# Gate logits from the already turned rows and from attention, with centred and projection-folded gate weights

**Trace summary.** How to read it: one execution, slowest core, us unless ns; L and a number is a source line. 1 busy time by engine, 2 the same in 40 slices (tenths; PEclk the granted TensorE clock), 3 DMA queues, 4 the chain that set the end, 5 groups by cost and what they waited for, 6 DMA issues and landing times. The chain is left out here.

```text
span 3441.0 us, 72804 instructions
## 1 busy us (share of the span) xinstructions
PE 3236.5 (94%) x27400; PEld 2045.2 (59%) x27400; DVE 2232.4 (65%) x3804; ACT 1337.0 (39%) x2231; POOL 882.6 (26%) x1350
## 2 busy tenths in 40 slices
PE   4999999999999999999999999999999948999998
PEld 3666666666666666666666666666666635555554
DVE  4656565656565666666565656565656577777776
ACT  2443434343434343444434343434343435222221
POOL 1111111212121212121111111111212132676776
PEclk9999999999999999999999999999999969999999
DMA  4212122222222122212121212122222113338222
GB/s 152 83 64 100 68 95 72 92 80 84 89 74 100 70 93 73 99 64 100 64 100 64 100 64 100 68 95 73 91 83 81 65 44 125 102 100 288 81 66 65
DMA packets 148615, 306.78 MB, mean 89 GB/s; under 512 B 37628, under 2 KB 38396, under 8 KB 146144
## 3 DMA queue, kind: packets, MB, share of 16 engines
q1 hardware_dynamic: 109152, 253.68, 21.1%
q0 software_dynamic: 39424, 52.57, 4.9%
HBM read 213.45 MB, written 178.96 MB: 114 GB/s over the span
## 5 line engine op out<-in xcount | busy, mean ns | idle before, releaser
L367 PE MATMUL turn_ps<-wT_hi,qkv_hi_sb 128*128 128x384 f16 x1536 | 502.9, 327 | 1.2 <-DVE wT_lo L712 1.2
L368 PE MATMUL turn_ps<-wT_lo,qkv_hi_sb 128*128 128x384 f16 x1536 | 501.9, 327 | 0.0
L369 PE MATMUL turn_ps<-wT_hi,qkv_lo_sb 128*128 128x384 f16 x1536 | 501.8, 327 | 0.0
L693 DVE TENSOR_TENSOR x_lo<-x_raw_sb,x_hi 128x768 fp32r<-128x768 f32 x144 | 137.8, 958 | 466.0 <-ACT x_hi L567 466.0
L903 POOL TENSOR_TENSOR scores<-scores,row_max 128x768 f32<-128x768 f32 x48 | 91.8, 1913 | 1270.1 <-DVE row_max L781 1270.1
L367 PE MATMUL wide_ps<-tok_hi_sb,x_hi 128*128 128x512 f32 x864 | 356.6, 413 | 16.1 <-DVE x_lo L693 16.1
L369 PE MATMUL wide_ps<-tok_hi_sb,x_lo 128*128 128x512 f32 x864 | 342.6, 397 | 0.0
L368 PE MATMUL wide_ps<-tok_lo_sb,x_hi 128*128 128x512 f32 x864 | 342.4, 396 | 0.0
L588 ACT ACTIVATE kT_sb<-turn_ps,qkv_b_sb,down_sb 64x384 f32<-64x384 f32 x384 | 256.0, 667 | 122.6 <-PE turn_ps L369 120.1
L1298 PE MATMUL prod<-w_hi_sb,xT_hi 128*128 128x512 f16 x704 | 267.6, 380 | 0.2 <-DVE xT_lo L1250 0.2
L1299 PE MATMUL prod<-w_lo_sb,xT_hi 128*128 128x512 f16 x704 | 267.6, 380 | 0.0
(11 more groups left out here) (200 smaller groups left out, 6438.0 us busy)
## 6 DMA issues: line engine op xcount, KB each, us to landing
x_raw_sb<-in_patches SPq DMA_DIRECT2D x144, 384.0 KB, 4.8
token_rows<-xf_sb SPq DMA_DIRECT2D x48, 774.0 KB, 4.5
token_rows<-resid_sb SPq DMA_DIRECT2D x48, 768.0 KB, 3.7
out_rows<-resid_sb SPq DMA_DIRECT2D x48, 768.0 KB, 3.6
shift_scratch<-bd SPq DMA_DIRECT2D x48, 384.0 KB, 2.3
bd<-shift_scratch SPq DMA_DIRECT2D x192, 96.0 KB, 2.1
piece<-in_expert_pieces SPq DMA_DIRECT2D x48, 341.5 KB, 3.2
w_raw_sb<-in_expert_wT SPq DMA_DIRECT2D x16, 1024.0 KB, 6.6
```

Of the source, the lines that this page charges most:

```text
L367: pe.matmul(out, a_hi, b_hi, start=first, stop=False)
L368: pe.matmul(out, a_hi, b_lo, start=False, stop=False)
L369: return pe.matmul(out, a_lo, b_hi, start=False, stop=last)
L693: dve.tensor_sub(x_lo[:, t, :], x_raw[:, t, :], x_hi[:, t, :].bitcast(F32)).then_inc(s["x_los"], 1)
```

**Timings so far.**

| what | value |
|---|---|
| time, median of 3 | 3440.02 us (3439.6 to 3442.33) |
| profiled execution | 3442.78 us, span 3441.0 us |
| TensorE busy | 3236.5 us (94%) |
| VectorE, ScalarE, GpSimd busy | 2232.4, 1337.0, 882.6 us |
| loop, 200 to 2600 us: TensorE busy, clock | 2323.5 of 2400 us, 1.00 |
| one step: `turn_xf` starts, the next product starts | 992.33, 993.69 us |
| one step: gate matmuls start, the content scores after them start | 997.07, 998.37 us |
| preparation: ScalarE's first split of the token weights starts | 26.63 us |
| preparation: last run of beta products on TensorE | 30.12 us, for 1.50 us |
| first token product of the loop | 49.20 us |
| last group: row statistics done, gate transposes start | 2779.3, 2790.42 us |

**Task.**

```python
h = patches(x) @ tok_w.T + tok_b                       # 32 images x 576 positions, D = 512
r = layernorm(h)                                       # input of the attention block
wn = layernorm(r) * ln_gamma + ln_beta                 # its own norm
attn_vec = rel_attention(wn @ Wqkv.T, Wr, biases)      # over the 32 images, 8 heads
h = h + (r + attn_vec @ Wo)
# ffn: 16 experts, the row is normalised first
xf = layernorm(h)
logits = xf @ switch_w.T + switch_b                    # the gate
probs = softmax(logits); routes = argmax(probs)        # capacity 1.2 * N / E, then expert matmul
out = where(keep, expert(xf, routes), xf) * max(probs)
h = h + out
```

**Modification.** The gate's input is `layernorm(resid + attn @ Wo)`. With gate weights whose mean over D is subtracted (`gate_centred`) the row's mean drops out. The logits become the sum of two products, each scaled per row afterwards: `u` (already turned as `wT`) with the centred weights, and `attnT` with the weights folded through the output projection, `Wo` times `gate_centred`. `turn_xf`, `xf_turned` and `xf_lo` go. The preparation turns the output weights, centres the gate weights, and folds them. In the loop the gate of group i is now multiplied in step i, the first part after `project(i, (0, 1))`, the second after `project(i, (2,))`. Each product is written for four positions of 32 rows into four different 32-partition stretches of the result, so that one transpose by VectorE brings all logits back. GpSimd works out the row scales.

```diff
-QKV, OUT, GATE, ATTN, BETA = range(5)
+QKV, OUT, GATE, FOLD, ATTN, BETA = range(6)
+PEAKS, POWERS = BETA + 1, ATTN + 1
 # prepare, ScalarE
+            for c in range(DC):
+                act.wait_ge(out_mm, c + 1)
+                act.activation(out_turned[:, c, :], out_ps[:, c % 2, :], ACT.Copy).then_inc(out_turns, 1)
             act.wait_ge(tok_in, 16)
             for c in range(KC):
                 act.activation(sb["tok_hi"][:, c, :], tok_raw[:, c, :], ACT.Copy).then_inc(his, 1)
 # prepare, VectorE
+            dve.wait_ge(mean_mm, 1)
+            dve.scalar_tensor_tensor(out=gate_centred[:], in0=peak_ps[:, 0, P:P + EXPERTS].unsqueeze(1).broadcast_to([P, DC, EXPERTS]),
+                                     scalar=-1.0 / D, in1=gate_raw[:], op0=ALU.mult, op1=ALU.add).then_inc(mean_taken, 1)
...
+            gate_pair(0, gate_centred[:], GATE)
+            dve.wait_ge(fold_mm, 1)
+            gate_pair(1, fold_ps.rearrange("p (c e) -> p c e", c=DC), FOLD)
 # prepare, TensorE
+            for c in range(DC):
+                last = pe.matmul(peak_ps[:, 0, P:P + EXPERTS], sb["ones"][:], gate_raw[:, c, :], start=c == 0, stop=c == DC - 1)
+            last.then_inc(mean_mm, 1)
...
+            pe.wait_ge(out_in, 16)
+            for c in range(DC):
+                wait(pe, out_turns, c - 1)
+                for e in range(DC):
+                    last = pe.transpose(out_ps[:, c % 2, e * P:(e + 1) * P], out_raw[:, e, c * P:(c + 1) * P], sb["ident"][:])
+                last.then_inc(out_mm, 1)
...
+            for e in range(DC):
+                for c in range(DC):
+                    last = pe.matmul(fold_ps[:, e * EXPERTS:(e + 1) * EXPERTS], out_turned[:, c, e * P:(e + 1) * P], gate_centred[:, c, :],
+                                     start=c == 0, stop=c == DC - 1)
+            last.then_inc(fold_mm, 1)
 # tower, TensorE
-            def turn_xf(g, last_group):
...
-            def gate(g):
-
-                pe.wait_ge(s["xfT_los"], DC * g + DC)
-                pe.wait_ge(s["h2_ready"], TPG * g + TPG)
+        gate_ps = bd_ps[:, :, 0:TPG * IMAGES]
+            def gate(g, part):
+
+                x_hi, x_lo = ((wT_hi, wT_lo), (attnT_hi, attnT_lo))[part]
                 for c in range(DC):
-                    for half in (attnT_hi, attnT_lo):
-                        last = pe.matmul(wide_ps[0:2 * EXPERTS, 1, 0:GTOK], sb["gate_w"][:, c, :, :].rearrange("p a e -> p (a e)"),
-                                         half[:, c, :], start=c == 0 and half is attnT_hi, stop=c == DC - 1 and half is attnT_lo)
-                last.then_inc(s["gate_mm"], 1)
+                    for half in (x_hi, x_lo):
+                        for q in range(QUADS):
+                            rows = slice(q * IMAGES, (q + 1) * IMAGES)
+                            last = pe.matmul(gate_ps[rows, part, :], sb["gate_w"][:, part, c, :, :].rearrange("p a e -> p (a e)"),
+                                             half[:, c, :].rearrange("p (t k) -> p t k", t=TPG)[:, :, rows],
+                                             start=c == 0 and half is x_hi, stop=c == DC - 1 and half is x_lo)
+                if part == 1:
+                    last.then_inc(s["gate_mm"], 1)
 # position_scores, TensorE
-                                    (s["attn_los"], DC * g)], pe_passed)
+                                    (s["logits_read"], g)], pe_passed)
 # values, TensorE
-                    elif t == 1:
-                        wait(pe, s["logits_read"], g)
-                    else:
+                    elif t == 2:
 # step, TensorE
-                if not first:
-                    turn_xf(i - 1, False)
                 values(i, (0,))
                 content_scores(i, 0)
-                if not first:
-                    gate(i - 1)
                 content_scores(i, 1)
...
                 project(i, last, (0, 1))
+                gate(i, 0)
                 if not last:
                     turn_u(i + 1, False)
                 project(i, last, (2,))
+                gate(i, 1)
 # tower, ScalarE: xf_turned is gone; VectorE: xf_lo is gone
+            def take_logits(g):
+
+                dve.wait_ge(s["gate_mm"], g + 1)
+                wait(dve, s["logits_added"], 2 * g)
+                dve.transpose(halves[:], gate_ps.rearrange("p w (t b) -> p w t b", t=TPG)).then_inc(s["logits_read"], 1)
 
             def gate_logits(g):
 
-                dve.wait_ge(s["gate_mm"], g + 1)
-                for q in range(QUADS):
-                    rows = slice(q * IMAGES, (q + 1) * IMAGES)
-                    ins = dve.transpose(halves[rows, :].rearrange("p (t b) -> p t b", t=TPG),
-                                        wide_ps[0:2 * EXPERTS, 1, 0:GTOK].rearrange("p (t b) -> p t b", t=TPG)[:, :, rows])
-                ins.then_inc(s["logits_read"], 1)
                 dve.wait_ge(s["logits_read"], g + 1)
...
+                dve.wait_ge(s["gate_scaled"], g + 1)
+                dve.tensor_tensor(halves[:], halves[:], gate_scale[:].unsqueeze(3).broadcast_to([P, 2, TPG, 2 * EXPERTS]), ALU.mult
+                                  ).then_inc(s["logits_scaled"], 1)
+                dve.wait_ge(s["logits_scaled"], g + 1)
+                dve.reduce_sum(logits[:], halves[:].rearrange("p w t (a e) -> p t e w a", a=2), AX.XY).then_inc(s["logits_added"], 1)
 # step, VectorE: take_logits(i - 1) comes first, ahead of piece_peak(i)
 # tower, GpSimd: two more operations in coefficients2, and after residual(i)
+            def spreads(g):
+
+                pool.wait_ge(s["coef_work"], 10 * g + 10)
+                wait(pool, s["gate_scaled"], g)
+                pool.tensor_tensor(spread[:, 0, :], work[:, 1, :], scale[:, 1, :], ALU.mult).then_inc(s["spread_work"], 1)
...
```

More of the change, by code:

```diff
@@ L94, in prepare @@
         gamma_peak = buf("gamma_peak", [P, DC])
[L95 to L99, removed]
+        row_peak = buf("row_peak", [P, PEAKS])
+        top_peak = buf("top_peak", [PEAKS, 1])
+        peak_diag = buf("peak_diag", [PEAKS, PEAKS])
+        peak = buf("peak", [P, PEAKS])
+        exponent = buf("exponent", [P, 2, POWERS], I32)
+        gate_centred = buf("gate_centred", [P, DC, EXPERTS])
+        out_turned = buf("out_turned", [P, DC, D])
         gamma_up = buf("gamma_up", [P, DC])
@@ L103, in prepare @@
         peak_ps = ctx.enter_context(nc.psum_tensor("peak_ps", [P, 2, D], F32))
+        out_ps = ctx.enter_context(nc.psum_tensor("out_ps", [P, 2, D], F32))
+        fold_ps = peak_ps[:, 0, 2 * P:2 * P + DC * EXPERTS]
         tok_in, out_in, small_in, wr_in = (sem(f"{n}_in") for n in ("tok", "out", "small", "wr"))
@@ L107, in prepare @@
         peaked, topped, peaks_mm, scaling = (sem(n) for n in ("peaked", "topped", "peaks_mm", "scaling"))
+        mean_mm, mean_taken, out_mm, out_turns, fold_mm = (
+            sem(n) for n in ("mean_mm", "mean_taken", "out_turn_mm", "out_turns", "fold_mm"))
         beta_summed, projected, rk_ready, gap_ready, gap_mm, prep_done, zeroed = (
@@ L136, in _ @@
                 act.activation(sb["tok_hi"][:, c, :], tok_raw[:, c, :], ACT.Copy).then_inc(his, 1)
-            act.wait_ge(scaling, 11)
+            act.wait_ge(scaling, 12)
             for c in range(DC):
@@ L158, in magnitude @@
                 return dve.tensor_reduce(out, x, axis=AX.X, op=ALU.max, apply_absolute_value=True).then_inc(peaked, 1)
-            magnitude(row_peak[:, GATE:GATE + 1], gate_raw[:].rearrange("p c e -> p (c e)"))
+            dve.wait_ge(mean_mm, 1)
+            dve.scalar_tensor_tensor(out=gate_centred[:], in0=peak_ps[:, 0, P:P + EXPERTS].unsqueeze(1).broadcast_to([P, DC, EXPERTS]),
+                                     scalar=-1.0 / D, in1=gate_raw[:], op0=ALU.mult, op1=ALU.add).then_inc(mean_taken, 1)
+            dve.wait_ge(mean_taken, 1)
+            magnitude(row_peak[:, GATE:GATE + 1], gate_centred[:].rearrange("p c e -> p (c e)"))
             magnitude(row_peak[:, BETA:BETA + 1], beta[:])
+            dve.memset(row_peak[:, FOLD:FOLD + 1], 0.0)
             for c in range(DC):
@@ L189, in _ @@
             dve.wait_ge(peaks_mm, 1)
-            dve.reduce_max(top_peak[:], peak_ps[0:5, 0, 0:P], AX.X).then_inc(topped, 1)
+            dve.reduce_max(top_peak[:], peak_ps[0:PEAKS, 0, 0:P], AX.X).then_inc(topped, 1)
             dve.wait_ge(topped, 1)
-            dve.tensor_scalar(peak_diag[:], sb["ident"][0:5, 0:5], top_peak[:], None, ALU.mult).then_inc(topped, 1)
+            dve.tensor_scalar(peak_diag[:], sb["ident"][0:PEAKS, 0:PEAKS], top_peak[:], None, ALU.mult).then_inc(topped, 1)
             dve.wait_ge(peaks_mm, 2)
-            link(dve.tensor_copy(peak[:], peak_ps[:, 1, 0:5]))
+            link(dve.tensor_copy(peak[:], peak_ps[:, 1, 0:PEAKS]))
+            link(dve.tensor_tensor(peak[:, FOLD:FOLD + 1], peak[:, OUT:OUT + 1], peak[:, GATE:GATE + 1], ALU.mult))
             link(dve.scalar_tensor_tensor(out=peak[:, ATTN:ATTN + 1], in0=peak[:, ATTN:ATTN + 1], scalar=peak[:, BETA:BETA + 1],
```

(115 more changed lines are left out.)

**Outcome.** The kernel now needs 2.8% less time.

The changed kernel takes 3345.42 us (median of 4 runs, 3341.48 to 3346.16) against 3440.58 us, a ratio of 0.972 with the interval 0.970 to 0.974: 95 us faster. The forecast was 3348 us. The profiled execution took 3341.48 us, its span is 3339.7 us.

The account below looks back on a forecast made before the run. The prediction took TensorE to bound the main loop. Its terms, 3440 - 99 (loop) - 6 (loop end) + 9 (preparation), gave 3344 us; it said 3348 us, range 3318 to 3392 us.

Parts of the forecast that it names:

- TensorE sets the pace; freed work counts in full: Main loop: TensorE bounds the chip, standing still in only three places; net 2.1 us a step, 99 us over 47 steps.
- 3.7 us are freed per step: TensorE, each of 47 steps: twelve turns 1.36 us, eight gate matmuls 1.30 us, two waits 0.46 and 0.56 us go.
- 64 gate matmuls at 17 ns, 1.1 us a step: TensorE in the loop: 64 added gate matmuls of 96 columns, priced like the position scores, cost 1.1 us a step.
- The wait before attention grows by 0.5 us: TensorE before attention: shifted scores' return holds VectorE's score sum, 3.2 us earlier against TensorE's 3.7; 0.5 us becomes waiting.
- Preparation +9 us: Before the loop: ScalarE turns output weights before splitting token weights; with turns, copies and folding, 9 us more.
- 6 us at the end of the loop: End of the loop: turning, splitting and gate leave the chain to the last logits, 6 us off.
- The other side: Gate matmuls expose weight loads, 4.5 us a step against 3.7 freed; about 3481 us; slower by over 0.2%: chance 0.04.

**Why the prediction was right in its sum, and where a term was mis-sized.**

**What made the kernel faster.** The main cause is the layout of the gate: four positions side by side instead of one stretch of 32 partitions. Put into the old kernel alone it gave 87 of the 95 us (3355.0 us); with the layout alone undone the changed kernel took 3428.2 us, 83 us more. Not turning the normalised rows, with the folded and centred weights that make this possible, gave 14 us by itself (3442.3 to 3428.2 us) and 8 to 10 us on top of the layout, where the two ratios to the kernel before, 0.9745 and 0.9721, have intervals that just overlap.

The turns and the stand ahead of them are 1.99 us of TensorE's time a step, but next to the new layout nearly all of it is paid back: the gate costs 1.26 us instead of 0.34 us (64 matmuls in two runs among full-width ones, where the layout alone has 32 among other narrow ones), and the wait before attention is 1.26 us instead of 0.55 us. That leaves 0.36 us a step; measured are 0.33 us (54.65 to 54.32 us). Set against the kernel with the layout alone, the loop is 15 us shorter, the preparation 9.9 us longer, and the way to the expert stage 5.7 us shorter.

**The forecast and its sum.** The terms added up to 3344 us, 3348 us was said without a reason for the difference, and 3345.4 us was measured. The freed time and the cost of the gate were each put 0.2 us a step too low, which cancels, and the saving at the end of the loop was put 2.5 us too low. That the sum is nearer than its terms is luck.

**TensorE sets the pace; freed work counts in full: right.** A step took 56.43 us before and 54.32 us after, 2.11 us less where 2.1 us were forecast. The loop gave 98.5 us where 99 us were forecast.

**3.7 us are freed per step: about right, counted a little short.** The forecast took the turns (1.36 us), the gate (1.30 us) and the two stands that the profile prints, 0.46 and 0.56 us. Read by distances, 3.9 us were freed. From the end of the keys' product to the values it was 1.99 us before (991.70 to 993.69 us), and nothing stands there after. From the end of the first tile of values to the second it was 3.48 us before and 1.57 us after. The end of a product is its start plus 0.162 us (384 columns) or 0.216 us (512 columns). TensorE in a step before, then in a step after:

```profile
991.54 0.33 PE L369 MATMUL turn_ps<-wT_hi,qkv_lo_sb 128*128 128x384 f16 x1
993.69 0.38 PE L367 MATMUL wide_ps<-qkv_hi_sb,wT_hi 128*128 128x512 f16 x1
996.07 0.38 PE L369 MATMUL wide_ps<-qkv_hi_sb,wT_lo 128*128 128x512 f16 x1
999.76 0.39 PE L367 MATMUL wide_ps<-qkv_hi_sb,wT_hi 128*128 128x512 f16 x1 [0.56 <-DVE halves L726]
```

```profile
974.61 0.38 PE L413 MATMUL wide_ps<-qkv_hi_sb,wT_lo 128*128 128x512 f16 x1
976.39 0.39 PE L411 MATMUL wide_ps<-qkv_hi_sb,wT_hi 128*128 128x512 f16 x1
```

The forecast did not say which part of the change takes the stands away. The layout alone took away the one for the logits (24.1 us in 43 steps) and left the one ahead of the turns as it was (19.7 us in 43).

**64 gate matmuls at 17 ns, 1.1 us a step: the step that failed in its mechanism.** The forecast priced them one by one, by the position scores, whose 48 instructions take 17 ns each. Measured: 10.6 ns each, 0.68 us in all, and 0.26 to 0.32 us more each time that a run of narrow matmuls stands among full-width ones. The sum, 1.26 us, is near the forecast by luck. With both products issued in one run the kernel took 3327.7 us, 18 us less, with the same 64 matmuls; between the content scores, narrow too, 32 of them cost 0.34 us and nothing more at their ends. The Trainium skill, "TensorEngine Tiling (Array Packing)", section "Key Properties", says that changing the tiling mode drains TensorE. The traces agree with that in kind: 0.09 us pass ahead of the first narrow matmul and 0.10 to 0.22 us behind the last, and among narrow neighbours nothing does. That the time is a drain was not isolated.

**The wait before attention grows by 0.5 us: right.** It went from 0.76 to 1.26 us, because VectorE's score sum was no longer held by the gate but by the shifted scores, which come back from DRAM (VectorE stood 110.4 us for them in 44 steps). Taking the position scores before the third patch split sent them out earlier and took the wait away: the changed kernel then took 3280.4 us, 65 us less, where the wait itself is 1.26 us x 47 = 59 us; on the old kernel the same swap gave 24 us and left the wait at 0.76 us. So the limit is one that the change uncovered. It also hides what not turning the rows is worth. If the swap gave the same 24 us with the layout alone, that kernel would be at about 3331 us, an estimate (3355.0 - 24), against the 3280.4 us with both; this pair was not run.

**Preparation +9 us: right.** +9.4 us. With the split of the token weights put ahead of the copies of the turned output weights the first token product started 4.5 us earlier, in one execution; so about half of the growth is the order on ScalarE, as the forecast had it.

**6 us at the end of the loop: under-sized.** From the last row statistics to the expert stage 17.40 us became 8.91 us, 8.5 us. In the kernel before TensorE mostly stood in that stretch (6.24 of 17.40 us busy), and its granted clock was 0.55 on average, near the lower level of 1.2 GHz. The eight old gate matmuls followed each other in 0.32 us where the loop has 0.163 us, so from the first of them to VectorE's transposes it took 2.78 us instead of 1.50 us (997.07 to 998.57 us in the loop); from the first turn to the last split it took 3.95 us instead of 3.42 us. The forecast took the pieces at the loop's length. These two readings are 1.8 us of the 2.5 us it was short; the rest is open, and no run isolated the clock. Two of the old gate matmuls there:

```profile
2787.93 0.53 PE L440 MATMUL wide_ps<-attnT_lo,gate_w_sb 128*32 128x384 f16 x1
2788.25 0.53 PE L440 MATMUL wide_ps<-attnT_hi,gate_w_sb 128*32 128x384 f16 x1
```

**The other side, gate matmuls that do not overlap and expose their weight loads at 70 ns each:** did not occur; four of them start in 0.042 us, and the kernel became faster.

**What to carry to other kernels.**

Where a product fills only 32 of the 128 result partitions, split its columns over the four stretches: here the same columns took a quarter of the time (0.34 us instead of 1.30 us), and the result came out in the layout that one transpose could read. Place such narrow matmuls next to other narrow ones, or in one run, since every run among full-width ones cost about 0.3 us here. After taking work off the engine that sets the pace, ask what then ends last on the way to its next stand; here a DRAM round trip had been hidden, and moving one instruction ahead of another was worth 65 us.

**What the runs showed of the hardware that was not expected.**

- Four fp16 matmuls of 96 columns, each with 32 columns of weights and each into its own 32-partition stretch, start within 0.042 us; one of 384 columns into a single stretch takes 0.163 us: a factor of 3.8. The Trainium skill, "TensorEngine Tiling (Array Packing)", section "Theoretical Speedup", gives up to 4 for a dimension of at most 32, and the trace is near it.
- A run of matmuls into 32-partition stretches among full-width ones costs 0.26 to 0.32 us above its own length, and 0.19 to 0.26 us where all its matmuls go into one stretch.
- The time of VectorE's transposes here follows the elements of one partition, not the number of partitions: four of 32x96 into the four stretches took 1.13 us together, one of 128x96 with the same elements took 0.28 us, and one of 128x192 took 0.38 us.
